# Graph network kernel: the edge weights of the message product read from SBUF instead of from a copy in PSUM

### What is the reference?

```python
h = typed_linear(feat[src], W, etype)
att = jax.nn.sigmoid(jax.nn.leaky_relu(h_l + h_r, NEG_SLOPE))
att = att * edge_weight[:, None]
msg = h3.transpose(0, 2, 1) * att[:, None, :]
agg = jax.ops.segment_sum(msg, dst, num_segments=n_nodes)
```

### Which lines change?

The copy of a row's 14 weights per partition into PSUM is dropped, with its semaphore; the product reads the weights, repeated over 64 features, where they lie in SBUF. It acts in `fast_path(0)` and `fast_path(1)`, 168 rows together. The gathered rows that are the other operand lie in SBUF before and after.

```diff
-                v, v_agg, s_zc, s_iota, s_weight = fs("v"), fs("v_agg"), fs("zc"), fs("iota"), fs("weight")
-
-                def weight(u):
-
-                    return ps_iota[:, P + u % 2 * JT:P + (u % 2 + 1) * JT]
+                v, v_agg, s_zc, s_iota = fs("v"), fs("v_agg"), fs("zc"), fs("iota")
...
                                     one_hot(hot[:, u % 2, :, :], A_REL, (i * rows_it + u) * JT, JT, WIN)
-                                    dve.tensor_copy(weight(u), edge[:, A_W, bass.ds((i * rows_it + u) * JT, JT)]).then_inc(s_weight, 1)
...
                                     dve.wait_ge(s_got[u % RB], i * (rows_it // RB * JT * 16) + (u // RB + 1) * JT * 16).then_inc(s_idx_free[u % RB], 1)
-                                    take(dve, s_weight)
-                                    dve.tensor_tensor(rows[:, u % RB, :, :], rows[:, u % RB, :, :], weight(u).rearrange("p (k o) -> p k o", o=1).to_broadcast([P, JT, F]), ALU.mult).then_inc(s_wm, 1)
+                                    dve.tensor_tensor(rows[:, u % RB, :, :], rows[:, u % RB, :, :], per_edge(A_W, (i * rows_it + u) * JT, JT, F), ALU.mult).then_inc(s_wm, 1)
```

### What does the profiler show before the change?

The page is one execution under the profiler, slowest core; times in us unless marked ns, Lnnn a source line. Parts: engine busy times, 40 slices in busy tenths (PEclk is TensorE's granted clock), DMA queues, the critical chain, the costliest instruction groups (busy, mean ns, idle before and its releaser), DMA issues. The chain is left out here.

```text
span 4509.4 us, 63169 instructions
## 1 busy us (share of the span) xinstructions
PE 3113.8 (69%) x15806; PEld 1870.3 (41%) x15806; DVE 3065.2 (68%) x5423; ACT 1531.6 (34%) x3213; POOL 3113.0 (69%) x3196
## 2 busy tenths in 40 slices
PE   4576777777777777777655555556567777877897
PEld 3354444544545544454334444434432223233223
DVE  6777776776767777677455555555458787766767
ACT  3432332322323223223431212212235555544543
POOL 0477777777777777777077777777667777777744
PEclk7888888888988888889777878777769999988999
DMA  2333333333333333333322222222246655645655
GB/s 55 124 99 90 98 99 87 98 96 89 105 87 93 96 92 100 92 89 103 103 81 65 78 65 78 72 67 75 69 115 169 169 163 148 179 122 147 166 148 140
DMA packets 321034, 474.48 MB, mean 105 GB/s; under 512 B 77804, under 2 KB 111853, under 8 KB 320670
## 3 DMA queue, kind: packets, MB, share of 16 engines
q1 hardware_dynamic: 217422, 366.95, 24.6%
q0 software_dynamic: 100352, 102.96, 12.2%
q10 hardware_dynamic: 2896, 0.59, 0.1%
HBM read 266.31 MB, written 203.92 MB: 104 GB/s over the span
## 5 line engine op out<-in xcount | busy, mean ns | idle before, releaser
L857 POOL DMA_INDIRECT frows<-messages,fidx x2352 | 2260.3, 961 | 828.9 <-issue 669.9
L938 PE MATMUL fps_b<-hot_key,hot_lo 128*128 128x343 f32 x3136 | 1257.7, 508 | 432.4 <-PEq L67 421.2
L999 DVE TENSOR_TENSOR strip<-strip,fps_b 128x343 f32 x1568 | 788.5, 503 | 550.1 <-DVEq L67 536.8
L872 ACT ACTIVATE turned<-fps_t 128x512 f32<-128x512 f32 (+1 forms) x754 | 432.0, 573 | 1763.4 <-ACTq L67 1759.7
L1228 POOL DMA_INDIRECT lrows<-messages,lidx x784 | 744.9, 950 | 284.6 <-issue 222.2
L928 PE MATMUL fps_sum<-hot,frows 128*64 128x80 f32 x4704 | 542.8, 298 | 538.9 <-PEq L67 538.9
L938 PEld LDWEIGHTS fps_b<-hot_key,hot_lo 128*128 128x128 f32 x3136 | 545.1, 208 | 764.9 <-issue 717.6
L928 PEld LDWEIGHTS fps_sum<-hot,frows 128*64 128x64 f32 x4704 | 514.5, 192 | 632.9 <-issue 632.9
L967 DVE TENSOR_SCALAR hot_key<-iota_f,edge 128x343 f32<-128x343 f32 x1574 | 757.6, 481 | 0.0
L922 PE MATMUL fps_t<-ident,strip 128*128 128x128 f32 x2842 | 476.6, 292 | 50.9 <-PEq L67 50.8
L922 PEld LDWEIGHTS fps_t<-ident,strip 128*128 128x128 f32 x2842 | 382.0, 152 | 256.8 <-issue 130.7
(11 more groups left out here) (217 smaller groups left out, 1851.1 us busy)
## 6 DMA issues: line engine op xcount, KB each, us to landing
adj<-turned SPq DMA_DIRECT2D x696, 256.0 KB
edge<-adj SPq DMA_DIRECT2D x201, 512.0 KB
frows<-messages,fidx POOLq DMA_INDIRECT x2352, 2.4
adj_x<-adj SPq DMA_DIRECT2D x63, 512.0 KB
messages<-msg SPq DMA_DIRECT2D x14, 1120.0 KB, 4.6
lrows<-messages,lidx POOLq DMA_INDIRECT x784
edge<-adj SPq DMA_DIRECT2D x19, 384.0 KB
edge<-adj SPq DMA_DIRECT2D x24, 256.0 KB
```

What stands on the lines that cost most here:

```text
L857: pool.indirect_dma_start(rows[:, q, k, :], None, tab_l[l].ap(), bass.IndirectOffsetOnAxis(ap=idx[:, q, k:k + 1], axis=0)).then_inc(s_got[ ...
L872: act.activation(turned[j][:, 0:(b - a) * P], ps_t[j][:, 0:(b - a) * P], ACT.Copy).then_inc(s_t_free, 1)
L938: pe.matmul(ps_b[n % KB][:, 0:NT * TWIN], hot_lo[:, s % 2, k, :], hot_key[:, n % KB, :], start=True, stop=True).then_inc(s_b, 1)
L999: dve.tensor_tensor(part, part, ps_b[n % KB][:, 0:NT * TWIN].rearrange("p (h w) -> p h w", w=TWIN), ALU.add).then_inc(v, 1)
```

### How long did it take before?

| | before |
|---|---|
| median of 3 runs | 4509.46 us (4502.8 to 4512.29) |
| profiled execution, its own time | 4512.29 us |
| span of its profile | 4509.4 us |
| granted TensorE clock, mean | 0.853 |

### What was predicted before the run?

The prediction took GpSimd's gathers to bound both loops and summed 4509 us before, 50 for the first loop, 8 for the second and about 7 for earlier hits to 4574 us, range 4535 to 4622.

### Faster or slower?

Change in run time: +0.55%.

The changed kernel takes 4531.97 us (median of 5, 4529.73 to 4533.83) against 4509.93 us before (median of 5): a ratio of 1.0055, 95% interval 1.0043 to 1.0067, so 22 us slower. I had forecast 4574 us with a range of 4535 to 4622: the right direction, with an increase three times too large.

A forecast was written before the change was run, and what follows sets the result against it.

The forecast's parts named there:

- Does a product of two SBUF operands hold a gather: Both loops: a gather begun under a product of two SBUF operands takes longer, 1.23 us instead of 0.95 in one case.
- The finer rule of the forecast: Both loops: a gather needs something of SBUF about 0.13 us after its start and stands if a product runs then.
- What a product costs in the first loop: First loop: a 1.08 us product against a 1.25 us period, any phase, costs 0.47 us; 112 rows, some 50 us.
- Whatever holds up a gather is added to the end: Both loops: GpSimd bounds them and VectorE, about 70% busy, is off the path, so gather delays lengthen the kernel.
- The second loop, 15 us of the sum: Second loop: most products narrowly miss the next gather, 56 rows add 5 to 10 us; earlier hits add about 7.
- the about 7 us: Second loop: without the removed wait products may start sooner and hit gathers, up to 1 us each, 50 us at most.
- Dropping the copies saves nearly nothing: Both loops: 168 copies of 163 ns, 27.5 us of VectorE, go; as VectorE has slack, this saves nearly nothing.

### Why the forecast had the direction right and the size wrong

The main cause of the slowdown is the one forecast. VectorE's product, once both of its operands lay in SBUF, held up GpSimd's gathers that began under it, until the product had ended; only gathers begun in its last 0.12 us were spared. With that operand changed and the weight copies kept, the kernel took 4538 us against 4511, and the mean gather grew from 961 to 975 ns. With the copies removed and constants in PSUM as the operand the gathers stayed at 960 ns. The changed kernel took 4532 us, 22 us more than before. In the changed kernel a gather that began 0.69 us into a 1.08 us product took 1.21 us instead of 0.94. The net of 22 us is this cost less a part that VectorE's lag behind the gathers took up.

**Does a product of two SBUF operands hold a gather: right.** It was read from one product in the last part of the kernel before, which ran from 3303.69 to 3304.92 us and stretched a gather begun at 3304.50 to 1.23 us. The Trainium skill, "SBUF — State Buffer", section "SBUF: two separate sides", has VectorE and GpSimd share a pair of SBUF ports under an exclusive lock, which a VectorE instruction with two SBUF inputs takes against a GpSimd instruction that reads SBUF. The traces agree in the outcome: held gathers end about 0.82 us after such a product's end. They do not bear out the statement there of the Trainium skill that whichever starts first keeps the pair for its whole instruction: a product that began 0.09 us after the start of a 0.94 us gather ran its ordinary 1.09 us. The finer rule of the forecast, that a gather stands if a product runs 0.13 us after its start, was half right: it fits the gathers begun near a product's end, but 30 products of the second loop began 0.04 to 0.13 us after a gather's start and held none.

**What a product costs in the first loop: 0.47 us forecast, 0.40 us measured.** Gathers that ran beside the 112 products were 48 us longer in sum than at 0.94 us each, against 3 us before. The forecast took any moment as equally likely and one gather held by one product alone. In fact 71 gathers that began under a product were held, for 33 us in sum, and 12 more for 1.2 us each: they began under `hot_key` (VectorE's 0.45 us comparison that often comes right ahead of the product) and were held through the product too. So part of the agreement is luck: these 12 made up for products that held nothing.

**"Whatever holds up a gather is added to the end", as VectorE is not on the path: the step that failed in the first loop.** From the first gather to the last the loop grew by 39.6 us, not the 50 forecast; against the 45 us that the products added, some 5 us were saved where gathers met other VectorE operations less. And of the 39.6 us only 26.2 reached the loop's last product. In the kernel before, VectorE's side was the slower of the two: its last product came 19.2 us after the last gather, without waiting for it. A delay of the gathers first used up that lag, which was 5.9 us after the change: 13.4 of the 39.6 us went there. The forecast had read GpSimd's regular gathers, with no waits between them, as the sign that GpSimd set the end. With four row buffers VectorE fell more than a row behind and no wait showed on GpSimd; the lag at the loop's end would have shown it, and was in the trace of before.

**The second loop, 15 us of the sum: also failed.** 5 to 10 us were forecast, and about 7 more for products that might start earlier and hit. Measured was -1.4 us. That most products there narrowly miss was right; the few hits cost 4.4 us. But gathers that began under `hot_key` lost 5 to 6 us instead of about 10, which the forecast did not have, and the about 7 us were put on a danger that was not there: the products did begin earlier, 0.12 us after a gather's start in the median instead of 0.20, but even at 0.04 us none held that gather. The earlier start came with the operand and not with the dropped wait: the median was 0.13 us with the operand in SBUF and the wait kept, and 0.21 with the wait dropped and the operand in PSUM. That the timing protects this loop was tested: with 0.97 us of VectorE work in PSUM put ahead of each product there in the changed kernel, 54 gathers were held for 0.70 us each on average and the kernel took 4577 us; with the same work ahead of a product with its weights in PSUM it took 4519 us.

**"Dropping the copies saves nearly nothing": wrong by itself, hidden in the result.** With the copies dropped and constants in PSUM as the operand, the kernel took 4523 us, 12.5 us more than before, and not a little less. The gathers were not slower; VectorE's side was, with its last product 34 us behind the last gather. It waited more for TensorE, whose sum of a row took 2.12 us at the granted clock 1.00 and 3.96 us at 0.50; 59 of the first loop's 112 sums were slow there (3.5 us or more), against 51 before. The mean granted clock of whole executions fell from a median of 0.851 to 0.846. Over the executions of the kernel before, each 0.001 less of clock went with some 2.2 us more, so that is an estimate of about 11 of the 12.5 us. Why the slower clock met more sums there is not settled. With only the second loop changed (the later product, weights in PSUM) 56 sums of the first loop were slow, so the removal need not be the only reason. In the changed kernel 57 were slow, but the delayed gathers closed the loop, so the two costs do not add: the last product of the first loop came 2003.6 us after the first gather before, 2019.2 us with the copies dropped alone, 2029.8 us with both parts of the change.

The sum forecast was 65 us: 50 for the first loop and 15 for the second. The profiled executions show 26.2, then 4 us more up to the second loop's first gather, whose cause is open, and -1.4: 28.8 us together, against 22 us between the medians. So of the 36 us that the forecast was above the profile, 10 are the size of the gathers' delay in the first loop, 13 the lag that took up delay, and 16 the second loop, less the 4 that stay open. The measured time fell 3 us below the range, which had no case in which VectorE's lag in the first loop took up a third of the delay.

### What carries over to other kernels?

Before moving a VectorE operand from PSUM to SBUF, look whether GpSimd starts gathers in the same stretch; with two SBUF operands each such instruction can stop a gather that begins under it until it ends, and the copy into PSUM took 0.16 us here, against 0.40 us of delay for each product in the first loop. When two engines run a loop through several buffers, regular work without waits on one does not make it the limit: compare, at the end of the loop, when each does its last piece, and expect a delay of the faster side to be paid only beyond what that lag can shrink by (here from 19.2 to 5.9 us). What a collision costs depends on the phase; where a wait fixes the phase, read it from the timeline instead of taking an average.

### What did the runs show of the hardware that was not expected?

A gather can be passed over between two VectorE instructions: with `hot_key` (0.45 us) and the product (1.08 us) back to back, one took 2.12 us instead of 0.94. The most that `hot_key` alone added to a gather before the change was 0.39 us, and the most that the product alone added after it was about 0.9 us. And gathers are sensitive only near their start: a product that began 0.04 to 0.20 us after it, 48 times in the second loop of the changed kernel, left that gather and the next at 0.94 to 0.95 us. With the products there put off to 0.91 to 1.05 us after a gather's start, the next gather was held for 0.6 to 0.75 us.
